# Cross-attention with a memory FFN: the tail reordered over all engines, the last group's states in float32

## What was changed

All of it lies in the tail.

- The last group's transposed states are copied out once, as float32 (`late_hT`); its query and uncertainty products are then float32 products of one pass, and the low parts on VectorE go. The two tiles of a half lie side by side in the two halves of the partitions for the query, and their slot scores go to two banks, which one operation of VectorE reads.
- Five early tiles go over ScalarE and GpSimd (before: eight), seven over VectorE (before: four). The seven are finished between the steps of the last group's choice; after the late gate only the four late tiles are left.
- The gelu of the last group is done once for four tiles, not in two halves. Weight and bias of the gate go into the tanh's scale and bias. Part of the late gate moves to GpSimd.
- Tile 1 of the last group is normalised by ScalarE, and its residual added by GpSimd. ScalarE calls Ln and Tanh once on dummy data.
- Five filler products of TensorE (`keep_warm(HOLD_TAIL)`) go. Banks and the order of the stores are set anew.

The diff, cut to its core:

```diff
+        late_query = spare[3][:, 0:PAIR]
+        late_hT = spare[2 * NG - 1]
-        SHARED = [t for pair in PAIRS[0:4] for t in pair]
-        FINISHED = [*PAIRS[4], *range(TILES - TPG, TILES), *PAIRS[5]]
+        BY_VECTOR = [*PAIRS[0], PAIRS[1][1], PAIRS[3][0], PAIRS[4][0], PAIRS[3][1], PAIRS[4][1], L + 1, L, L + 2, L + 3]
+        BY_SCALAR = [PAIRS[1][0], *PAIRS[2], *PAIRS[5]]
...
         # TensorE
-            late_query(0, HIGH)
-            pe.wait_ge(learned_ok, g)
-            late_uncertainty(0, HIGH)
-            late_query(0, LOW).then_inc(query_ps, 1)
-            late_uncertainty(0, LOW).then_inc(unc_ps, 1)
-            keep_warm(HOLD_TAIL, proj_ps[1])
+            late_query_products(0)
+            pe.wait_ge(z_ok, g)
+            late_uncertainty(0)
...
+            early_up(0)
+            late_query_products(1)
+            pe.wait_ge(logit_ok, DONE_PAIRS + 1)
+            early_up(1)
+            late_slots(1, out_ps)
+            late_uncertainty(1).then_inc(unc_ps, 1)
+            pe.wait_ge(result, 2)
+            transpose_weights(g - 1, proj_ps[1])
+            pe.wait_ge(gated, 1)
+            pe.wait_ge(result, 3)
+            early_up(2)
+            ...
+            early_up(3)
+            slot_down(g - 1, proj_ps[1])
+            ...
+            early_up(4)
+            pe.wait_ge(gated, 3)
+            early_up(5)
+            late_transpose(0, proj_ps[1])
+            late_transpose(1, out_ps[1])
+            late_learned(proj_ps[0])
+            late_down(0, proj_ps[1])
+            late_down(1, out_ps[1])
+            pe.wait_ge(result, 7)
+            pe.wait_ge(learned_ok, DONE + 1)
+            late_up_projection(0)
+            late_up_projection(1)
-            pe.wait_ge(gated, 8)
-            early_up(4, proj_ps)
-            pe.wait_ge(result, 2)
-            early_up(5, proj_ps)
...
         # ScalarE
+            nc.scalar.activation(table[:, 0:1], ones_m[:, 0:1], ACT.Ln)
...
             nc.scalar.activation(log_var[:, :], hvar[:, :], ACT.Ln, bias=1.0, accum_out=lvs[:, 0:1]).then_inc(lv_ok, 1)
+            nc.scalar.activation(table[:, 1:2], ones_m[:, 0:1], ACT.Tanh)
...
         # VectorE
             late_routes(0)
-            late_hidden_low(1, out_ps)
             late_replace(0)
+            late_logits(0)
             late_keep(0)
-            down_low(g - 1, proj_ps[0])
+            finish_early((0, 1))
+            late_logits(1)
+            finish_early((2,))
             late_routes(1)
-            late_gelu_argument(0)
             late_replace(1)
-            late_gelu(0)
+            gelu_argument(g)
+            finish_early((3,))
+            down_low(g - 1, proj_ps[1])
             late_keep(1)
-            late_gelu_argument(1)
-            late_down_low(0)
+            gelu(g)
+            finish_early((4, 5, 6))
...
-            finish_pair(4)
-            for t in range(TILES - TPG, TILES):
-                dve.wait_ge(late_up, (t - TILES + TPG) // 2 + 1)
-                finish(t, late_values[t % TPG])
-            finish_pair(5)
+            for i in range(7, len(BY_VECTOR)):
+                dve.wait_ge(late_up, (BY_VECTOR[i] - L) // 2 + 1)
+                finish(BY_VECTOR[i])
```

More of the change, by code:

```diff
@@ L169, in xattn_ffn_kernel @@
         lvs = sb("lvs", [P, 2])
-        half_b2 = sb("half_b2", [P, 1])
+        half_b = sb("half_b", [P, 3])
+        half_w, half_bias, half_b2 = (half_b[:, i:i + 1] for i in range(3))
+        table = sb("table", [P, 2])
         ones_m = sb("ones_m", [P, P])
@@ L174, in xattn_ffn_kernel @@
         score_ps = [stack.enter_context(nc.psum_tensor(f"score_ps{i}", [P, GROUP], F32)) for i in range(2)]
[L175 to L179 removed]
+        pv_both = stack.enter_context(nc.psum_tensor("pv_ps", [P, 2, GROUP], F32))
+        out_both = stack.enter_context(nc.psum_tensor("out_ps", [P, 2, HID], F32))
+        pv_ps, out_ps = ([both[:, i, :] for i in range(2)] for both in (pv_both, out_both))
+        pair_banks = ((proj_ps[0], proj_ps[1]), (pv_ps[0], pv_ps[1]), (pv_ps[0], pv_ps[1]),
+                      (proj_ps[0], out_ps[0]), (score_ps[0], score_ps[1]), (pv_ps[0], pv_ps[1]))
+        late_banks = (out_ps[0], score_ps[1], proj_ps[0], score_ps[0])
+        bank_of = dict((t, bank) for pair, banks in zip(PAIRS, pair_banks) for t, bank in zip(pair, banks))
+        bank_of.update((L + p, late_banks[p]) for p in range(TPG))
         xt_banks = (*out_ps, *pv_ps)
@@ L377, in store @@
                 sp.dma_start(out[tile * P:(tile + 1) * P, :], x_res[:, tile, :]).then_inc(stored, 16)
[L379 to L392, removed]
+            for which, i in STORES:
+                sp.wait_ge(result if which is BY_VECTOR else shared_result, i + 1)
+                store(which[i])
             sp.wait_ge(stored, 16 * TILES)
@@ L809, in late_query @@
[L809 to L815, removed]
+            def late_query_products(half):
+                pe.wait_ge(hT_ok, DONE_TILES + 2 * half + 2)
+                for c in range(KC):
+                    for i in range(2):
+                        at = c * GROUP + half * PAIR + i * P
+                        last = nc.tensor.matmul(score_ps[1][i * BOT:(i + 1) * BOT, half * P:(half + 1) * P],
+                                                fw[:, F_Q + c * BOT:F_Q + (c + 1) * BOT], late_hT[:, at:at + P],
+                                                start=c == 0, stop=c == KC - 1)
+                last.then_inc(query_ps, 1)
@@ L816, in late_slots, with late_uncertainty @@
+            def late_uncertainty(half):
+                for c in range(KC):
+                    at = c * GROUP + half * PAIR
+                    last = nc.tensor.matmul(score_ps[0][:, half * PAIR:(half + 1) * PAIR],
+                                            fw[:, F_U1 + c * UNC:F_U1 + (c + 1) * UNC], late_hT[:, at:at + PAIR],
+                                            start=c == 0, stop=c == KC - 1)
+                return last
+            def late_slots(half, banks):
                 pe.wait_ge(query_ok, DONE + half + 1)
-                rows = slice(half * BOT, (half + 1) * BOT)
@@ L818, in late_slots, with late_transpose @@
                 for i in range(2):
-                    last = nc.tensor.matmul(pv_ps[half][:, i * PAIR:(i + 1) * PAIR], queryT[rows, i * P:(i + 1) * P],
+                    rows = slice(i * BOT, (i + 1) * BOT)
+                    last = nc.tensor.matmul(banks[i][:, 0:PAIR], late_query[rows, half * P:(half + 1) * P],
                                             keys_m[rows, :], start=True, stop=True)
                 last.then_inc(slot_ps, 1)
-            def late_transpose(half):
+            def late_transpose(half, bank):
@@ L827, in late_transpose, with late_down @@
                     p = 2 * half + i
-                    last = nc.tensor.transpose(pv_ps[half][:, i * P:(i + 1) * P], late_logit[:, p * P:(p + 1) * P], ident)
+                    last = nc.tensor.transpose(bank[:, i * P:(i + 1) * P], late_logit[:, p * P:(p + 1) * P], ident)
                 last.then_inc(wT_ps, 1)
-            def late_down(half):
+            def late_down(half, bank):
                 pe.wait_ge(wT_ok, DONE + half + 1)
@@ L834, in late_down, with late_learned @@
                     p = 2 * half + i
-                    last = nc.tensor.matmul(pv_ps[half][p * VB:(p + 1) * VB, 0:P], av_down, late_wT[:, p * P:(p + 1) * P],
-                                            start=True, stop=True)
+                    last = nc.tensor.matmul(bank[p * VB:(p + 1) * VB, PAIR:PAIR + P], av_down,
+                                            late_wT[:, p * P:(p + 1) * P], start=True, stop=True)
                 last.then_inc(down_ps, 1)
[L839 to L845, removed]
+            def late_learned(bank):
+                pe.wait_ge(gelu_ok, DONE + 1)
+                for p in range(TPG):
+                    last = nc.tensor.matmul(bank[:, p:p + 1], z[:, p * P:(p + 1) * P],
+                                            fw[:, F_U2:F_U2 + 1], start=True, stop=True)
@@ L1200, in late_down_copy @@
+            def late_down_copy(half, bank):
                 rows = slice(half * BOT, (half + 1) * BOT)
                 act.wait_ge(down_ps, DONE + half + 1)
-                nc.scalar.activation(dT[rows, 0, g, :], pv_ps[half][rows, 0:P], ACT.Copy,
+                nc.scalar.activation(dT[rows, 0, g, :], bank[rows, PAIR:PAIR + P], ACT.Copy,
                                      scale=DOWN_SCALE).then_inc(down_ok, 1)
[L1205 to L1219, removed]
-                nc.scalar.activation(learned[:, TPG * g + 2 * half:TPG * g + 2 * half + 2], score_ps[half][:, 0:2],
-                                     ACT.Tanh, scale=0.25, bias=half_b2[:, :]).then_inc(learned_ok, 1)
+            def late_uncertainty_copy():
+                act.wait_ge(unc_ps, DONE + 1)
+                nc.scalar.activation(z, score_ps[0][:, :], ACT.Identity, bias=fw[:, F_B1:F_B1 + 1]).then_inc(z_ok, 1)
@@ L1223, in late_residual, with late_learned_function @@
```

(122 more changed lines are left out.)

163 lines of the change are left out of this document (51 added, 112 removed).

## The computation

```python
x = x + xattn(layernorm(x), ctx, ctx, mask, Wq, Wk, Wv, Wo)
h = layernorm(x)
query = h @ Wq.T                                        # 512 -> 64
scores = (query @ Wr.T) . (aux_keys @ Wr.T) / sqrt(48) + log_rel
top_scores, top_idx = top_k(scores, 8)                  # of 128 slots
w = softmax(query . aux_keys[top_idx] / sqrt(64) + log_rel[top_idx])
aux_out = (w @ aux_values[top_idx]) @ Wvd.T @ Wvu.T     # 512 -> 32 -> 512
log_var = log1p(var(h))
learned = (gelu(h @ Wu1.T + bu1) @ Wu2.T + bu2)[..., 0]
u = clip(log_var / (mean(log_var) + 1e-6) * 0.5 + sigmoid(learned) * 2.5, 0, 5)
gate = sigmoid(gate_w1 * clip((u - 0.5) / 1.5, 0, 1) + gate_bias)
gate = where(gate < 0.05, 0, gate)
x = x + (h + gate[..., None] * aux_out)
```

## Baseline

| | before |
|---|---|
| median of 3 runs | 1073.31 us (1073.08 to 1074.12) |
| profiled execution, its own time | 1073.65 us |
| profiled execution, its span | 1071.8 us |
| TensorE busy | 1038.8 us (97%) |
| VectorE busy | 872.4 us (81%) |
| ScalarE busy | 390.5 us (36%) |
| GpSimd busy | 460.7 us (43%) |
| mean granted TensorE clock | 0.989 |

### Profiler output for the unedited kernel

One profiled execution on the slowest core, in us unless ns is written; L12 is line 12 of the kernel. 1 busy time (PEld: TensorE's weight loads), 2 busy tenths in 40 slices (PEclk: granted clock), 3 DMA queues, 4 the chain that ended last, 5 costly groups with the idle time before them and its releaser, 6 DMA issues.

```text
span 1071.8 us, 18911 instructions
## 1 busy us (share of the span) xinstructions
PE 1038.8 (97%) x7624; PEld 553.9 (52%) x7624; DVE 872.4 (81%) x1304; ACT 390.5 (36%) x698; POOL 460.7 (43%) x393
## 2 busy tenths in 40 slices
PE   8999999999999999999999999999999999999994
PEld 6555554455555554455555554455555545554551
DVE  6999887778878887778878787779788888888785
ACT  4565322333334322333333322333334233333554
POOL 4674444433344444433344434434333443543433
PEclk9999999999999999999999999999999999999995
DMA  9101201111111201111111101111120000000004
GB/s 370 61 26 55 70 21 45 46 46 38 43 36 45 69 21 46 46 45 40 41 35 46 45 21 45 46 45 44 61 82 22 20 21 11 11 21 21 20 2 157
DMA packets 45862, 53.25 MB, mean 50 GB/s; under 512 B 3792, under 2 KB 37200, under 8 KB 45136
## 3 DMA queue, kind: packets, MB, share of 16 engines
q1 hardware_dynamic: 44624, 50.27, 14.4%
q10 hardware_dynamic: 1152, 1.78, 0.5%
HBM read 47.58 MB, written 4.46 MB: 49 GB/s over the span
## 4 chain that ended last, share of the span: by engine, by line
PE 78%; DVE 13%; ACT 3%; issue 2%; DMA 2%; POOL 1%; ACTq 0%; SPq 0%; DVEq 0%
PE proj_ps L401 39%; PE out_ps L401 26%; PE score_ps L450 4%; PE pv_ps L472 4%; DVE rot_s L1510 3%; PE score_ps L458 2%; DVE rot_c L1515 2%; DVE rot_c L1507 2%; DVE attn L1476 1%; DMA m_u<-mask_t_dram 1%; DVE kT L1542 1%; DVE xT L1502 1%; DMA rden<-rden_d 1%; DVE x_res L1572 1%; PE pv_ps L401 1%
## 5 line engine op out<-in xcount | busy, mean ns | idle before, releaser
L401 PE MATMUL proj_ps<-xT,w 128*128 128x512 f16 x1524 | 350.6, 380 | 2.0 <-DVE rden L1510 1.1
L401 PE MATMUL out_ps<-w,attn 128*128 128x512 f16 x1536 | 351.8, 379 | 0.0
L401 PEld LDWEIGHTS out_ps<-w,attn 128*128 128x128 f16 x1536 | 149.8, 98 | 179.8 <-issue 1.6
L401 PEld LDWEIGHTS proj_ps<-xT,w 128*128 128x128 f16 x1524 | 141.8, 98 | 177.8 <-issue 18.4
L1305 POOL TENSOR_TENSOR qT<-rot_c,qT 128x512 f16<-128x512 f32 x128 | 148.4, 1159 | 145.0 <-ACT qT L937 145.0
L1507 DVE TENSOR_TENSOR rot_c<-proj_ps,cos_q 128x512 f32<-128x512 f32 x128 | 87.7, 686 | 125.5 <-PE proj_ps L401 125.3
L1510 DVE TENSOR_TENSOR rot_s<-proj_ps,sin_q 64x512 f32<-64x512 f32 x256 | 176.1, 688 | 3.4
L1351 POOL TENSOR_TENSOR e<-e,mask 128x512 f32<-128x512 f32 x64 | 81.2, 1291 | 218.3 <-ACT e L1062 218.3
L953 ACT CAST prob<-e 128x512 f16<-128x512 f32 x64 | 39.6, 618 | 336.7 <-POOL e L1356 336.7
L1356 POOL TENSOR_TENSOR e<-e,rden 128x512 f32<-128x512 f32 x64 | 81.9, 1280 | 178.5 <-DMA rden<-rden_d 178.4
L1515 DVE TENSOR_TENSOR rot_c<-rot_c,rot_s 128x512 f32<-128x512 f32 x155 | 142.3, 918 | 5.3
(11 more groups left out here) (260 smaller groups left out, 879.5 us busy)
## 6 DMA issues: line engine op xcount, KB each, us to landing
w_raw<-weights_dram SPq DMA_DIRECT2D x28, 640.0 KB, 4.0
rden<-rden_d SPq DMA_DIRECT2D x128, 128.0 KB, 2.9
out_dram<-x_res SPq DMA_DIRECT2D x14, 256.0 KB, 2.2
x_res<-x_dram SPq DMA_DIRECT2D x3, 1024.0 KB, 17.9
w<-weights_dram SPq DMA_DIRECT2D x2, 640.0 KB, 12.3
cT<-ctx_t_dram SPq DMA_DIRECT2D x4, 256.0 KB, 5.1
x_res<-x_dram ACTq DMA_DIRECT2D x4, 256.0 KB, 5.5
cT<-ctx_t_dram SPq DMA_DIRECT2D x1, 1024.0 KB, 12.9
```

The source lines that it names most:

```text
L401: last = nc.tensor.matmul(out_ap, a, b, start=i == 0, stop=i == len(terms) - 1)
```

## On the chip

Faster: a run takes 0.96% less time than it did.

| | before | after |
|---|---|---|
| median of 4 runs each, measured together | 1073.5 us (1073.08 to 1074.12) | 1063.53 us (1062.14 to 1064.0) |
| profiled execution, its own time | 1073.65 us | 1063.1 us |
| profiled execution, its span | 1071.8 us | 1061.3 us |
| mean granted TensorE clock | 0.989 | 0.992 |
| TensorE busy | 1038.8 us | 1035.8 us |

The ratio after to before is 0.9904, with a 95% interval of 0.9887 to 0.9922: 10.3 us faster at 1073.5 us, between 8.4 and 12.1. TensorE is busy for 3.0 us less, 1.3 of it the filler products, and VectorE for 4.2 us less; most of what went are waits in the tail.

The account below looks back on a forecast made before the run. The prediction took a chain of handovers between engines, none full, to bound the last 40 us. Gains of 4.0 + 1.5 + 0.5 = 6.0 us took 1073.3 to 1067.3 us, between 1063.5 and 1071.5.

Parts of the forecast that it names:

- the term behind the late gate: From late gate to last finish: four late tiles instead of eight, no idling for an early pair's product; 4.0 us off.
- the term ahead of the gate: Before the late gate: VectorE's gelu wait, low parts and doubled gelu steps go, early finishes come in; 1.5 us net gain.
- the gate's own chain: At the late gate in the tail: a shorter gate chain, 0.5 us gained.
- The float32 products, counted as even: Last group's query and uncertainty: 2.2 us a half at most against 1.5, but no wait for a low part; even.
- The last store takes about 4 us more in either kernel: End of the span: the last store lands about 4 us later in both kernels; early stores should not hold it up.
- The way to a slower kernel: Tail without fillers: clock falls to 0.50 before 1040 us, bank waits add 3 us; 1076.2 us; slower 0.07.

## Looking back

### Why the prediction was wrong

The forecast was 1067.3 us, between 1063.5 and 1071.5, and 6 us faster; measured are 10.0 us by the medians (1073.5 to 1063.53 us), 10.3 by the ratio of 0.9904 (0.9887 to 0.9922). The median lies at the lower edge of the range, and the ratio makes 1063.0 us of 1073.3, just below it. The direction held, and so did the term behind the late gate. The sum was too small by 4 us, as the term ahead of the gate had the wrong mechanism and was too small, and the stores were taken as unchanged. By the traces the tail got 11.0 us shorter and the span 10.5.

- **Behind the late gate, forecast 4.0 us: right.** With four finishes behind the gate instead of eight, and no early pair's product to wait for, the stretch from gate to last finish went from 7.4 to 3.55 us, 3.8 us less: 2.6 us for four finishes fewer, and 1.2 us because VectorE waits 0.82 us for a product instead of 2.02. Both were tried apart: three early finishes put back behind the gate made the changed kernel 2.0 us longer and left the gate where it was, since VectorE then only waited 2.5 us ahead of it; and the kernel before with its late tiles finished first, so that no finish waits, got 1.9 us shorter with eight finishes still there.
- **Ahead of the gate, forecast 1.5 + 0.5 us: the step that failed.** The stretch from the last addition of attention output to the gate became 5.8 us shorter. The forecast took 0.5 us for the gate's own chain, which became 0.7 us shorter, and 1.5 us for all that stands ahead of it, which became 5.0 us shorter. It had netted VectorE's removed work and its wait of 2.47 us for the first half's gelu against four early finishes that come in, as if VectorE's sum set the gate. The chain of waits runs over several engines' lists instead, and their order set a part of it. In the kernel before, the second half's choice on VectorE stood behind the first half's gelu, and the exponentials on ScalarE behind the second half's gelu. With only the choice moved ahead, the row maximum came 4.5 us sooner, the gate 1.2 us; with the exponentials moved ahead too, the gate came 2.0 us sooner, on otherwise the same kernel. The last three finishes that came in cost nothing ahead of the gate, since VectorE waits 2.5 us there without them.
- **TensorE's list and its fillers, which the sum left out.** In both kernels the chain of waits runs through TensorE up to the second half's uncertainty products, and these ended 2.4 us sooner, 11.9 us after the last addition instead of 14.3. Most of it lies ahead of the second half's transposes: five filler products went (1.12 us), the transposes of an early group's weights moved behind (0.50 us), and the first half's slot products take 0.63 us of the chain instead of 1.06. Of these only the fillers were tried: put back, they made the changed kernel's tail 1.15 us longer. The forecast named them only as what holds up the clock.
- **The float32 products, counted as even: nearly right.** In the first half the query took 1.09 us and the uncertainty 2.0 us, 3.1 together, against 3.14 us in float16. The forecast's bound of 2.2 us a half fits the uncertainty; for the query it was twice what was measured, as the two tiles' products now run beside one another. With the float16 parts put back the tail was 0.5 us longer.
- **"The last store takes about 4 us more in either kernel": wrong, by 1.4 us.** From last finish to end it was 3.97 us before and 2.55 after. About 2.6 us of the 4 are a store that nothing holds up (one lands 2.0 us after its issue at best), and 1.4 us were a backlog: ten stores of 256 KB behind one another at 375 to 392 GB/s. With two store instructions swapped in the kernel before, and no compute touched, 1.0 us of it went.
- **The way to a slower kernel, a clock that falls before 1040 us: it did not happen.** The granted clock was 1.00 up to 1040 us, 0.89 in the mean of 1040 to 1050 (0.96 before), 0.50 from 1050 on, as before. With the fillers back it was 1.00 up to 1050 us, and the tail was longer all the same.

The chain of waits through TensorE ahead of the second half's transposes, before (start us, us, what):

```profile
1033.08 0.50 PE proj_ps L649 x4
1033.57 3.07 PE score_ps L804 x24
1036.64 1.12 PE proj_ps L553 x10
...
1037.88 1.06 PE pv_ps L819 x4
```

And after:

```profile
1033.60 1.03 PE score_ps L804 x16
1034.64 1.92 PE score_ps L812 x8
...
1036.68 0.63 PE pv_ps L822 x4
```

**The main cause.** The tail was bound mainly by the order of the engines' lists: VectorE, ScalarE and GpSimd are as busy as before within 5 us. Of the 11.0 us by which the traces' tails differ, 5.2 lie behind the late gate. There early tiles, a wait for one of them and stores had been left to stand after the last value that everything waits for. Each was shown by a run: three early finishes put back behind the gate cost the changed kernel 2.0 us; in the kernel before, the wait was worth 1.9 us and two stores in the wrong place 1.0 us. The other 5.8 us lie ahead of the gate. By the traces 2.41 of them were gained up to the second half's uncertainty products, 0.64 from there to its row maximum, 1.25 from there to its exponentials, 0.74 from there to the gate's first late step (2.7 us instead of 3.45, as the gelu, done once for four tiles, is ready before the last exponentials and no longer 1.1 us after them), and 0.74 in the gate's own chain (2.2 us instead of 2.9), 0.5 of it in its first step. By runs, fillers and float16 parts together are 0.8 us of them in the changed kernel, and two moved lines were worth 2.0 us in the kernel before. The causes of the rest, about 3 us, were not tried apart and stay open, and terms found in two different kernels need not add up.

The changed kernel's chain of waits in its last stretch shows what binds now (start us, us, what):

```profile
1045.49 0.72 DVE x_res L1905
1046.21 0.17 issue
1046.38 1.17 DVE xT L1888
1047.55 0.02 issue
1047.58 1.38 DVE xT L1892
...
1050.46 0.66 PE out_ps L831 x2
1051.12 1.51 PE proj_ps L846 x8
...
1052.65 0.27 ACT learned L1216
```

An early finish stands ahead of the second half's choice (0.72 us), the choice's two long steps follow, and then the transposes and the learned part at a granted clock of 0.50. The first is the price of the finishes that moved, and less than the 2.6 us that four finishes took behind the gate.

### What to carry to other kernels

In a tail where no engine is full, look for the last value that everything waits for, and ask of every step behind it whether it needs that value; what does not goes into the waits ahead of it. Moving a step on one engine gives only what the next engine's list lets through: follow the value across the lists, and move both. If the distance from the last result to the end is longer than a lone store takes to land (2.0 us from its issue at best here), look for a backlog, and for ready stores that stand behind unready ones in their list.

### What the runs showed of the hardware

**VectorE's steps with two SBUF inputs are stretched beside GpSimd's additions.** In the kernel after, the same operation of the choice (L1892, 128x256, both inputs in SBUF) took 0.42 us for the first half, and 1.37 us for the second, while GpSimd was adding two tiles:

```profile
1039.64 0.42 DVE L1892 TENSOR_TENSOR xT<-xT 128x256 f32<-128x256 f32 x1
...
1045.99 2.67 POOL L1468 TENSOR_TENSOR x_res<-x_res,cT 128x512 f32<-128x512 f32 x2 [2.05 <-ACT cT L1233]
...
1046.38 1.16 DVE L1888 SCALAR_TENSOR_TENSOR xT<-xT 128x256 f32<-128x256 f32 x1
...
1047.58 1.37 DVE L1892 TENSOR_TENSOR xT<-xT 128x256 f32<-128x256 f32 x1
```

Both stretched steps are in the chain of waits, 1.7 us together over their first half's 0.41 and 0.42 us. The kernel before has the same (1.38 us for the same step). With the second half's choice moved ahead of the first half's gelu in it, that step started ahead of GpSimd's additions and took 0.42 us, which is 1.0 of the 4.5 us by which the row maximum came sooner there:

```profile
1047.67 0.42 DVE L1888 TENSOR_TENSOR xT<-xT 128x256 f32<-128x256 f32 x1
1048.05 2.49 POOL L1467 TENSOR_TENSOR x_res<-x_res,cT 128x512 f32<-128x512 f32 x2 [3.00 <-ACT cT L1236]
```

The late gate's first step, of only four columns, also waits. It took 0.93 us in the kernel before and ended with GpSimd's addition there; in the kernel after it took 0.45 us, again up to the end of an addition (1053.45 us):

```profile
1055.97 2.49 POOL L1467 TENSOR_TENSOR x_res<-x_res,cT 128x512 f32<-128x512 f32 x2 [3.38 <-ACT cT L1236]
...
1057.54 0.93 DVE L1965 SCALAR_TENSOR_TENSOR gate<-learned,gate 128x4 f32<-128x4 f32 x1
```

The finishes, which read one input from PSUM, keep their 0.74 us. By the Trainium skill, "GPSIMD Engine Reference", section "1. Specifications", GpSimd's SBUF interfaces are shared with VectorE, with contention for VectorE instructions that have two SBUF inputs. The traces agree for these steps.

**Small products on two halves of the array overlap.** Two slot products of 256 float32 columns took 1.13 us in the kernel before, where both tiles had the same 64 partitions and wrote to one bank, and 0.70 us in the kernel after, with the tiles in different halves and in two banks. The two were not tried apart. The Trainium skill, "TensorEngine Tiling (Array Packing)", section "Key Properties", has it that different tiles of the array can load weights and multiply in parallel, and the trace agrees.

**Stores from one core ran at 375 to 392 GB/s**, ten of 256 KB behind one another, eight from SyncE's list and two from ScalarE's. The Trainium skill, "DMA: Bandwidth & Descriptors", section "Specifications", gives about 358 GB/s as the limit of HBM for one core, which is half of a stack's 716 GB/s. The kernel runs on one core, and the measurement is above that figure and decides.
